# Cutting six layers at token 320, with half of the first tile left out in the later layers

**Trace summary.** One profiled execution on the slowest core, in us unless ns is written; L12 is line 12 of the kernel. 1 busy time (PEld: TensorE's weight loads), 2 busy tenths in 40 slices (PEclk: granted clock), 3 DMA queues, 4 the chain that ended last, 5 costly groups with the idle time before them and its releaser, 6 DMA issues. The chain is left out here.

```text
span 420.3 us, 10809 instructions; the slowest of 8 cores (414.2 to 420.3 us)
## 1 busy us (share of the span) xinstructions
PE 366.3 (87%) x3912; PEld 257.3 (61%) x3912; DVE 302.8 (72%) x690; ACT 311.7 (74%) x579; POOL 235.7 (56%) x189
## 2 busy tenths in 40 slices
PE   2967695899999999999999999999999999997673
PEld 1434333576675758677675757676676767676463
DVE  2566667787878787787878788787868778784612
ACT  2565235689797887979798798979798797977632
POOL 7360137666574776656684656756486656555120
PEclk9998678999999999999999999999999999999977
DMA  7950003163034622253430627303443212213000
GB/s 128 296 186 2 2 18 82 44 180 90 2 102 152 163 94 58 65 188 101 122 89 8 204 86 178 87 6 102 151 112 128 74 34 70 73 30 97 6 2 6
DMA packets 16756, 38.03 MB, mean 90 GB/s; under 512 B 3264, under 2 KB 5056, under 8 KB 15936
## 3 DMA queue, kind: packets, MB, share of 16 engines
q1 hardware_dynamic: 16704, 37.34, 31.5%
HBM read 19.04 MB, written 0.20 MB: 46 GB/s over the span
## 5 line engine op out<-in xcount | busy, mean ns | idle before, releaser
L756 POOL TENSOR_TENSOR ts<-u 128x1024 f32<-128x1024 f32 x36 | 84.9, 2360 | 63.5 <-DVE u L926 63.1
L1025 PE MATMUL pH<-w,xT 128*128 128x512 f32 x144 | 76.3, 619 | 2.2 <-ACT xT L807 2.2
L761 POOL TENSOR_TENSOR ts<-ts,rs 128x1024 f32<-128x1024 f32 x36 | 67.7, 1902 | 10.9 <-DVE rs L916 10.9
L923 DVE TENSOR_TENSOR u<-pH,tab 128x512 f32<-128x512 f32 x72 | 49.6, 689 | 27.0 <-ACT sq L814 26.5
L767 POOL TENSOR_TENSOR pr<-pr,den 128x512 f32<-128x512 f32 x36 | 36.8, 1042 | 55.9 <-DVE den L951 55.9
L814 ACT ACTIVATE sq<-pH 128x512 f32<-128x512 f32 x72 | 42.4, 592 | 9.0 <-PE pH L1025 8.6
L926 DVE TENSOR_TENSOR u<-pH,tab 128x512 f32<-128x512 f32 x72 | 49.0, 680 | 0.0
L1034 PE MATMUL pT<-consts,ts 128*128 128x128 f32 x288 | 42.7, 284 | 4.7 <-POOL ts L761 4.7
L797 ACT ACT_TABLE_LOAD x35 | 44.9, 1283 | 0.6
L843 ACT ACTIVATE qBD<-pT 64x512 f32<-64x512 f32 x72 | 42.6, 592 | 3.3 <-PE pT L1034 2.4
L1071 PEld LDWEIGHTS pT<-pBD,vp 128*64 128x64 f32 x1152 | 36.3, 142 | 13.5 <-ACT pBD L863 13.5
(11 more groups left out here) (155 smaller groups left out, 616.9 us busy)
## 6 DMA issues: line engine op xcount, KB each, us to landing
vp<-vb SPq DMA_DIRECT2D x108, 128.0 KB, 2.4
w<-in_Wqkv SPq DMA_DIRECT2D x6, 1536.0 KB, 7.1
vp<-vb SPq DMA_DIRECT2D x60, 64.0 KB, 2.0
ffn<-in_ffn SPq DMA_DIRECT2D x6, 537.0 KB, 7.3
wo<-in_Wo SPq DMA_DIRECT2D x6, 512.0 KB, 6.5
rows<-in_rows SPq DMA_DIRECT2D x6, 192.0 KB, 5.7
consts<-in_consts SPq DMA_DIRECT2D x1, 384.0 KB, 9.9
att<-in_att SPq DMA_DIRECT2D x1, 320.0 KB, 7.7
```

What stands on the lines that cost most here:

```text
L756: nc.gpsimd.tensor_tensor(ts[:, i], u1[:, i], u2[:, i], ALU.add).then_inc(added[i], 1)
L761: nc.gpsimd.tensor_tensor(part, part, bcast(rs[:, i * H:(i + 1) * H], DH), ALU.mult)\
L923: nc.vector.tensor_tensor(u1[:, j, cols].rearrange("p (h d) -> p h d", d=DH), bank[:].rearrange("p (h d) -> p h d", d=DH), over_heads(tab[ ...
L1025: nc.tensor.matmul(ring.bank(kind, m, i)[:], xT[:, l % 2, t * P:(t + 1) * P], w[:, l % 2, c * HALF:(c + 1) * HALF], start=True, stop=True) ...
```

**Timings so far.**

| | before |
|---|---|
| time, median of 3 runs | 421.63 us |
| the profiled execution's own time | 422.08 us |
| its span on the slowest core (core 7) | 420.3 us |
| spans of the eight cores | 414.2 to 420.3 us |
| mean granted TensorE clock, by core | 0.962 to 0.970 |
| busy over the span: PE, PEld, DVE, ACT, POOL | 87%, 61%, 72%, 74%, 56% |

**Reference program.**

```python
for i in range(DEPTH):                       # 6
    x = attn_layer(shift_tokens(x), Wqkv[i], q_scale[i], k_scale[i], Wo[i]) + x
    x = ffn_layer(shift_tokens(x), ln_g[i], ln_b[i], W1[i], b1[i], W2[i], b2[i]) + x
# shift_tokens: half of the features come from the token before
# attn_layer: q, k, v = x @ Wqkv (16 heads of 64); l2norm and rotary on q and k;
#   windows of 32 tokens, each looks at itself and at the window before it (masked); softmax; @ Wo
# ffn_layer: layernorm, W1 (128 x 682), value * gelu(gate), W2
```

**Patch.** The cut moves: the early core takes tokens -64 to 319 (the first 64 are padding) and delivers 320, the late one takes 128 to 511 and delivers its last 192. Of tile 0 the first 64 rows are then not needed for queries from layer 2 on, nor for keys and values from layer 3 on. There the unit is "folded": its 64 tokens occupy half of the partitions, and half of the heads go to the other half, so that one bank of 128 x 512 holds what two held. In layer 0 each core needs 32 tokens more ahead of its tiles ("edge") as keys and values, and those also pass the first attention as a fourth, quarter tile. The order lists now serve three units, one layer, a pass, so that each tile has places of its own.

```diff
-        tiles = [1, 2, 3, 0] if late else [0, 1, 2, 3]
+        first = P if late else -64
+        own_tokens = np.arange(first, first + OWN * P) % L
...
+def folded(m, j):
+    return m % OWN == 0 and m // OWN >= 2 + j
+def rows_of(m):
+    return slice(64, P) if folded(m, 0) else slice(0, P)
+def pieces(m, j):
+    return (2 * j,) if folded(m, j) else (2 * j, 2 * j + 1)
+def takes(kind, m, i):
+    if kind in ("qk", "rope", "rotate"):
+        return i in pieces(m, i // 2)
+    if kind in ("v", "move_v"):
+        return i == 0 or not folded(m, 1)
+    if kind in ("scores", "max", "shift", "exp", "sum", "over", "probs", "values"):
+        return i == 1 or not folded(m, 0)
+    if kind.startswith("edge"):
+        return m == 0
+    return True
...
 TURN = {
     "tensor": [
-        ("values", 3, 1), ("values", 3, 0), ("rope", 2, 1), ("rope", 2, 0), ("out_w", 3, 0), ("rope", 2, 3),
...
+        ("f_shift", 2, 2, 0), ("rope", 1, 0, 3), ("rope", 1, 0, 2), ("v", 1, 1, 1), ("edge_rope", 1, 0, 0),
+        ("f_turn", 2, 2, 0), ("scores", 1, 0, 0), ("gate", 2, 2, 0), ("value", 2, 2, 0), ("scores", 1, 0, 1),
+        ("down", 2, 2, 0), ("x_turn", 1, 2, 0), ("v", 1, 1, 0), ("qk", 1, 2, 2), ("probs", 1, 0, 0), ("qk", 1, 2, 3),
...
+    steps = [(kind, OWN * (n - lag) + t, i) for n in range(min(lags), DEPTH + max(lags)) for kind, lag, t, i in turn
+             if 0 <= n - lag < DEPTH]
+    return [step for step in steps if takes(*step)]
...
-                    nc.tensor.matmul(ring.bank(kind, m, i)[:], xT[:, l % 2, t * P:(t + 1) * P],
-                                     w[:, l % 2, c * HALF:(c + 1) * HALF], start=True, stop=True).then_inc(ring.full, 1)
+                    if folded(m, c // 2) or (kind == "v" and folded(m, 1)):
+                        both = w[:, l % 2, c * HALF:(c + 2) * HALF]
+                        for p in range(2):
+                            if kind == "v":
+                                dst, own = bank[64 * p:64 * p + 64], both[:, p * HALF:(p + 1) * HALF]
+                            else:
+                                dst = bank[64 * p:64 * p + 64].rearrange("p (k x) -> p k x", x=P)
+                                own = both.rearrange("p (k f x) -> p f k x", f=2, x=P)[:, p]
+                            last = nc.tensor.matmul(dst, xT[:, l % 2, at + 64:at + P], own, start=True, stop=True,
+                                                    skip_group_check=True)
+                        last.then_inc(ring.full, 1)
...
+                elif kind == "edge_kv":
+                    for k in range(2):
+                        for g in range(4):
+                            at = (1 + k) * INNER + g * HALF // 2
+                            last = nc.tensor.matmul(tr.bank(kind, m, i)[EDGE * g:EDGE * (g + 1),
+                                                                        k * HALF // 2:(k + 1) * HALF // 2],
+                                                    xT[:, 0, 0:EDGE], w[:, 0, at:at + HALF // 2],
+                                                    start=True, stop=True, skip_group_check=True)
...
-                    nc.gpsimd.tensor_tensor(ts[:, i], u1[:, i], u2[:, i], ALU.add).then_inc(added[i], 1)
+                    n = HALF * len(pieces(m, i))
+                    nc.gpsimd.tensor_tensor(ts[:, i, 0:n], u1[:, i, 0:n], u2[:, i, 0:n], ALU.add)\
+                        .then_inc(added[i], 1)
...
-                        last = nc.tensor.matmul(tr.bank(kind, m, i)[:, 0:D], oT[:, m % 2, k], wo[:, l % 2, k],
+                        last = nc.tensor.matmul(tr.bank(kind, m, i)[own, 0:D], oT[:, m % 2, k, own], wo[:, l % 2, k],
...
-                        last = nc.tensor.matmul(tr.bank(kind, m, i)[0:fn, k * P:(k + 1) * P],
-                                                ffn[:, l % 2, first + f0:first + f0 + fn], xnT[:], start=True, stop=True)
+                        last = nc.tensor.matmul(tr.bank(kind, m, i)[0:fn, k * P:k * P + n],
+                                                ffn[:, l % 2, first + f0:first + f0 + fn], xnT[:, 0:n],
+                                                start=True, stop=True)
```

More of the change, by code:

```diff
@@ L73, in wait @@
     def wait(self, eng, m, i=0):
-        if m >= 0:
-            eng.wait_ge(self.sems[i], m + 1)
+        done = sum(self.counts(x, i) for x in range(m + 1))
+        if done:
+            eng.wait_ge(self.sems[i], done)
 class Ring:
@@ L87, in __init__, with last @@
                 self.place[key] = len(self.place)
+    def last(self, key):
+        while len(key) == 3 and key not in self.place and key[1] >= 0:
+            key = (key[0], key[1] - 1, key[2])
+        return self.place.get(key)
     def bank(self, *key):
@@ L247, in _ @@
             rope_tables(nc, pool, big, sems, 0)
-            for t in range(OWN - 1):
-                pool.wait_ge(var2_ready, t + 1)
-                nc.gpsimd.tensor_tensor(rs2[:, t:t + 1], ve2[:, t:t + 1], half[:, t:t + 1], ALU.pow)
+            edge = consts[:, C_ROT_EDGE:].rearrange("p (i d) -> p i d", i=2)
+            nc.gpsimd.tensor_tensor(big["tab_edge"][:], edge,
+                                    big["rows"][:, 0, 2 * DH:4 * DH].rearrange("p (i d) -> p i d", i=2), ALU.mult)\
+                .then_inc(sems["tab_ready"], 1)
+            for n, t in enumerate(OUT_TILES[:-1]):
+                pool.wait_ge(var2_ready, n + 1)
+                own = slice(0, tokens(t))
+                nc.gpsimd.tensor_tensor(rs2[own, t:t + 1], ve2[own, t:t + 1], half[own, t:t + 1], ALU.pow)
         @block.scalar
@@ L275, in step @@
                     tr.filled(act, kind, i)
-                    nc.scalar.activation(qT[:], tr.bank(kind, i)[:, 0:OWN * P], ACT.Identity,
+                    nc.scalar.activation(qT[:], tr.bank(kind, i)[:], ACT.Identity,
                                          bias=att[:, A_BQ:A_BQ + 1]).then_inc(tr.read(kind, i), 1)
@@ L303, in step @@
                     tr.filled(act, kind, i)
-                    nc.scalar.activation(cxT[:, i], tr.bank(kind, i)[:, 0:P], ACT.Copy).then_inc(tr.read(kind, i), 1)
+                    n = tokens(i)
+                    nc.scalar.activation(cxT[:, i, 0:n], tr.bank(kind, i)[:, 0:n], ACT.Copy)\
+                        .then_inc(tr.read(kind, i), 1)
                 elif kind == "q_ctx":
                     tr.filled(act, kind, i)
-                    nc.scalar.activation(cT[:, i], tr.bank(kind, i)[:, 0:2 * P], ACT.Copy).then_inc(tr.read(kind, i), 1)
+                    n = 2 * tokens(i)
+                    nc.scalar.activation(cT[:, i, 0:n], tr.bank(kind, i)[:, 0:n], ACT.Copy)\
+                        .then_inc(tr.read(kind, i), 1)
             for kind, i in FIRST["scalar"]:
@@ L433, in step @@
                     tr.filled(dve, kind, i)
-                    own = tr.bank(kind, i)[:, 0:2 * P].rearrange("p (g x) -> p g x", x=VCOLS)[:, :, 0:2 * (DH1 + 1)]\
+                    n = tokens(i)
+                    own = tr.bank(kind, i)[0:n, 0:2 * P].rearrange("p (g x) -> p g x", x=VCOLS)[:, :, 0:2 * (DH1 + 1)]\
                         .rearrange("p g (k x) -> p g k x", k=2)
[L436 to L439, removed]
+                    nc.vector.reciprocal(rd[0:n, i], own[:, :, :, DH1]).then_inc(rd_ready, 1)
+                    dve.wait_ge(rd_ready, OUT_TILES.index(i) + 1)
+                    nc.vector.tensor_tensor(cx[0:n, i].rearrange("p (g k d) -> p g k d", g=HP, k=2), own[:, :, :, 0:DH1],
+                                            rd[0:n, i].unsqueeze(3).broadcast_to([n, HP, 2, DH1]), ALU.mult)\
                         .then_inc(tr.read(kind, i), 1)
@@ L564, in step @@
                     tr.free(pe, kind, i)
+                    n = tokens(i)
                     for b in range(2):
-                        last = nc.tensor.transpose(tr.bank(kind, i)[:, b * P:(b + 1) * P], cT[:, i, b * P:(b + 1) * P],
+                        last = nc.tensor.transpose(tr.bank(kind, i)[0:n, b * P:(b + 1) * P], cT[:, i, b * n:(b + 1) * n],
                                                    ident)
@@ L571, in step @@
                     tr.free(pe, kind, i)
-                    nc.tensor.transpose(tr.bank(kind, i)[:, 0:P], cx[:, i], ident).then_inc(tr.full, 1)
+                    n = tokens(i)
+                    nc.tensor.transpose(tr.bank(kind, i)[:, 0:n], cx[0:n, i], ident[0:n, 0:n]).then_inc(tr.full, 1)
                 elif kind == "out":
@@ L576, in step @@
                     tr.free(pe, kind, i)
-                    nc.tensor.matmul(tr.bank(kind, i)[:, 0:D], cxT[:, i], att[:, A_O:A_O + D],
+                    n = tokens(i)
+                    nc.tensor.matmul(tr.bank(kind, i)[0:n, 0:D], cxT[:, i, 0:n], att[:, A_O:A_O + D],
                                      start=True, stop=True).then_inc(tr.full, 1)
@@ L581, in _, with table_of, moves @@
                 step(kind, i)
+def folded(m, j):
[14 more added lines that the diff above has]
+    return True
+def table_of(m, j):
+    l, t = divmod(m, OWN)
+    return (t - 1) % OWN if folded(l * OWN, j) else t
```

(107 more changed lines are left out.)

401 lines of the change are left out of this document (276 added, 125 removed).

**Effect.** The kernel now needs 3.7% more time.

The change makes the kernel slower: 436.92 us (median of 4 runs, 435.5 to 437.91) against 421.39 us (4 runs), a ratio of 1.0369 (95% interval 1.0337 to 1.0401). The prediction was 406, between 397 and 416.

The account below looks back on a forecast made before the run. TensorE was taken to bound the six layers. From 421.6 us, folding took off 21 and the additions put back 6, giving 406.6, so 406 us, between 397 and 416; faster by over 0.2%: 0.88.

Parts of the forecast that it names:

- What leaves TensorE should leave the span: Six layers: TensorE, busy 57.57 of 60 us, is the bound, so work removed there shortens the span; relief elsewhere gains nothing.
- The rival named in the prediction: Layers: a unit's own chain already fills a turn of three units; folding saves nothing, additions stand, 427 us; slower: 0.09.
- 21 us from folding: Folded tile 0: three units in layers 3 to 5 give 17 us, layer 2 drops 3.5 plus 0.5; together 21.
- 17 forecast: Layers 3 to 5: each folded unit drops 4.1 us of four TensorE groups plus 1.6 of projections; three units, 17 us.
- The guess that two projection matmuls of 64 output rows save only a quarter: Folded projections: halves overlap, but with only two in a run a quarter of 6.2 us is saved, 1.6 per unit.
- Additions 6 us: First attention's extra half tile, 3 us in chained engines, plus keys and values of the 32 extra tokens, 3 more.
- The new orders I set against the halved gate: Order lists: what the new orders lose is offset by the halved gate and mask passes, so neither enters the sum.

**Why the prediction was wrong.**

The kernel took 436.9 us where 406 was forecast: 15.5 us slower, not faster. The runs give this account; the kernel before took 421.4 to 422.1 us beside them. Old lists are the order lists of before, and "waits filled" means four useless matmuls ahead of each of TensorE's two longest waits of a layer:

| part | us | from |
|---|---|---|
| the 32 extra tokens and the rest of the additions | +5.8 | old lists, unfolded, two TensorE forms put back: 427.5 (before beside it 421.65) |
| the two forms: turn of tile 0 in two pieces, carry over 64 rows | +5.6 | the same without putting them back: 433.1 |
| new lists, TensorE's clock kept full | +10.3 | new lists, unfolded, waits filled: 443.3 |
| folding, under the new lists at full clock | -17.3 | changed kernel with the waits filled: 426.0 |
| clock at half after the two waits | +10.9 | changed kernel: 436.9 |

**Main cause.** Folding and the new lists returned a third of the time that was forecast for folding, and the additions and the clock each cost more than that. With the additions in place, the lists of before and nothing folded, the kernel took 433.08 us; with folding, the new lists and those two waits filled, so that TensorE's clock stayed full, 426.03. So folding and new lists together gave back 7.0 us, of 21 forecast for folding alone, against 11.4 us of additions; with the two waits left open, the half clock behind them took 10.9 more. The finer split of the 7.0 depends on the path. Under the new lists folding is worth 17.3 us, after the lists have lost 10.3; under the lists of before it is worth 4.0, and changing the lists with folding in place then costs 7.9, which is the clock's: with four useless matmuls ahead of each of the two waits the new lists are 3.0 us faster than the old ones.

**"What leaves TensorE should leave the span": the step that failed.** It read a share of 57.57 in 60 us as a bound that would give way. It was the bound in full layers: with the old lists and nothing folded, two new forms of TensorE's steps that take about 1 us more in a layer made it 1.0 us longer (57.4 in place of 56.4), and putting the old forms back took it away. But it stood hardly above the next one. With the old lists and folding, PE's busy time over three layers fell from 164.75 us (in 172) to 151.14 us (in 169), about 4.5 us a layer, and a layer only went from 57.4 to 56.5: PE's waits in three layers rose from 7.2 to 17.6 us, spread over six hand-overs of the units' own chains. The rival named in the prediction, that a unit's chain from the turn of its input to its down projection already fills the time, was close to the truth for those lists: folding is worth 4.0 us there, of 21 forecast. Whether the chains hold the layer or the fixed order of the lists does was not separated.

**"21 us from folding."** As an amount of TensorE's work it was near: 13.6 us of busy time in the three layers, of 17 forecast. That is in part luck, since two terms missed in opposite ways: with the old lists the projections dropped 7 to 8 us of their own busy time in three layers where 4.8 were counted, the values about 2.2 where 3.3 were. The guess that two projection matmuls of 64 output rows save only a quarter was low. They overlap almost fully. With the old lists and folding, 215 to 384 us, full passes and passes of 64 rows:

```profile
L1268 PE MATMUL pH<-w,xT 128*128 128x512 f32 x48 | 24.5, 603 | 1.9 <-ACT xT L943 1.9
...
L1264 PE MATMUL pH<-w,xT 128*64 128x512 f32 x24 | 6.5, 618 | 0.0
```

One is 24.5/48 = 0.51 us of PE's time, the other 6.5/24 = 0.27, and the two of a pair start 6 to 7 ns apart. The Trainium skill, TensorEngine Tiling (Array Packing), section Key Properties, says that different tiles can run their weight loads and matmuls in parallel; for the matmuls these rows agree.

**"Additions 6 us."** The terms named there, the first attention's extra part and the extra keys at 3 us each, are not told apart by any run. Without the two forms below, all the additions cost 5.8 us, of which 3.8 came before the first unit ended; that is near the forecast in sum. What was missed lies in the layers: the turn of tile 0's input became a transposition and a matmul into two halves of the bank (the steps behind it start 0.50 us later), and the shift's carry now contracts over rows 64 to 127 (0.28 us later at each of two units). Putting both back gave 5.6 us. They are part of the change and were taken as free. The Trainium skill, TensorEngine Tiling (Array Packing), section Key Properties, also says that a change of tiling mode drains TensorE. The carry's own pass lengthened by 21 ns (296 in place of 275), and the steps behind it start 0.28 us later, which fits with that; no run separates the drain from the passes.

**"The new orders I set against the halved gate": zero.** With nothing folded, the new lists cost 450.74 - 433.08 = 17.7 us, 7.4 of them through the clock. The other 10.3 are in waits that the lists bring with them: with the two waits filled, an unfolded layer takes 60.1 us against 57.4. Which pairs of steps hold that loop was not isolated.

**The clock was not in the sum at all.** Before, the granted clock stayed at 1.00 through the layers. After, PE waited up to 1.7 us at two places of a layer, was busy 1.43 and 1.89 of 3.4 us around them, and ran at half clock for the next 3.4 us; on the slowest core nine such stretches lie between 100 and 380 us, 30.7 us in all. With the waits filled there is none there, and the kernel takes 10.9 us less. The Trainium skill, TensorE: Matmul & The Clock Gate, section A second HAM failure mode: psum-queue depth-cycling, says that frequent short idle times between groups of matmuls make the clock swing between its two levels and cost throughput; the trace of the changed kernel agrees, with the numbers above. Short waits need not do it: with the lists of before and folding, PE waited 17.6 us in three layers, 1.6 us at one place of each with 1.60 of 3.4 us busy around it, and the clock stayed at 1.00.

**What to carry to other kernels.**

An engine that is 96% busy in a loop, as TensorE was here, is the bound for work added to it, but not for work taken away: look how far below lies the next loop of waits, and price a cut by that. With the lists unchanged, halving one of three interleaved units took 4.5 us of TensorE's time from a layer and shortened it by 0.9 us of 57.4; that the chains of the two whole units hold it there is argued from the waits. A new order that makes TensorE wait can cost twice, once for the wait and once for the clock behind it (10.9 us here), and useless matmuls in the wait are worth trying before the order is judged.

**What the runs showed of the hardware.**

In the changed kernel TensorE ran 3.4 us at half clock (1.2 in place of 2.4 GHz) behind waits of 1.7 and 1.5 us, with 1.43 and 1.89 of the 3.4 us before busy. With the old lists and folding it kept 1.00 through three layers with 17.6 us of waits, though one wait in each lasts 1.6 us, with 1.60 of 3.4 us busy around it. So the length of a wait and the busy time around it do not tell by themselves where the clock falls; what else decides stays open. Four bf16 matmuls of 512 columns ahead of each of the two waits kept the clock full and made the kernel 10.9 us faster for more work. Two f32 matmuls of 64 output rows each, on opposite halves of a bank's partitions, cost together nearly the same of TensorE's time as one of 128 rows (2 x 0.27 against 0.51 us).
